# An eight-core decoder: the second sequence's scans and projection moved up to the first bounce, and half of the distances loaded earlier

## The chip, the cores and the metric

The program runs on all 8 cores of one Trainium2 chip. Each core runs the same instructions on its own order of the eight sequences. The metric is the device time in microseconds of the slowest core. A core has a matrix engine (PE, with its weight loads shown apart as PEld), a vector engine (DVE), a scalar engine (ACT), a general engine (POOL) and a queue that issues transfers (SP). Each of them works through its instructions strictly in the order in which they are written; semaphores tie them together.

## The reference

Eight sequences of 256 tokens with 128 features pass through two layers. The part that matters here is the first half of layer 0, which every core computes for all eight sequences, since routing to experts with limited places needs every sequence's choice:

```python
x = x + _L0_attn_ref(_layernorm(x), W, b, Wd)            # gated linear recurrence, 256 states
x = x + _L0_xattn_ref(_layernorm(x), ctx, ctx, dist, ...)  # 16 heads, scores + -log(dist) * |scale|
x = x + _L0_ffn_ref(_layernorm(x), ...)                   # 8 experts, 2 a token, limited places
# layer 1: linear attention, mLSTM cross attention, 8 experts
```

The recurrence is `h_t = f_t * h_(t-1) + i_t * g_t` along the tokens (the reference writes it as a scan over logarithms). The cross attention takes its queries from the result of the recurrence, its keys and values from a context, and adds the logarithm of a 256 by 256 matrix of distances to the scores of every head.

## The kernel before

Each core puts its own sequence first (sequence 0 of its order) and then takes the other seven. Three kinds of work belong to each sequence k:

- `rnn(k)`: layer norm of x (lines 1396 to 1406 and 1386 on DVE, the root on POOL at 585), the turn and the gate products on PE (916, 924), three pairs of tanh on ACT (711), two small products on POOL (618, 621), the best candidate and the input on DVE (1413, 1508), two scans on DVE (1513), the output product on PE (933) and the sum into x (1516). The first sequence has its own copy of these steps in `opening` (1440, 1444, 1457).
- `proj(k)`: layer norm of the new x, keys and values on PE (938, 942), the key copy on ACT (761), the values on DVE (1528, `v_pad`), the turn (916), router logits and queries on PE (1020, 1021), the query copy on ACT (766), and a cut of queries and keys into three bf16 parts: DVE 1545, POOL 631, DVE 1548, POOL 634. POOL then scales the distances (637).
- attention in 16 units of two heads: scores on PE (1037), bias and minimum on DVE (1572), exponentials on ACT (787), turns on PE (1056), copies on ACT (774) or DVE (1555), weighted values on PE (1078).

The scores contract over 72 rows: nine pairs of parts by eight features. To get the parts from their layout into those rows they go to device memory and back, which is called the bounce: the parts are written (`bounce_q`, `bounce_k`, lines 486, 487, 497 and, for the first sequence, 534), SP waits for the landing, and six reads (line 483, `spread`) fill `qr` and `kr`. Attention of a sequence cannot start before its `kr` has landed. On SP, all transfers are issued from one list: behind the bounce of the second sequence come 1 MB of expert weights (507, 508) and 1 MB of `later_pack`.

The logarithms of the distances are taken on ACT in two halves of four sequences (`take_logs`, 718 to 721). `load_dist(0)` loads the first 1 MB at the start. `load_dist(1)` loads the second 1 MB; in front of it SP waits for a semaphore.

The order on each engine is not written out by hand. Every piece of work yields a due time in units of one sequence's attention, and `side_by_side` merges the pieces of all generators by these times, engine by engine, when the program is built. Attention's unit u is due at u/16. Steps of the opening have a time in microseconds, which `open_at` turns into units; so have the steps of the second sequence's `rnn(1)`, by the table `SECOND_RNN`. `proj(k)` is due at `k - 1.33 + step - PROJ_AHEAD[k]`. A due time says nothing about when an instruction runs, only what it stands behind. The two calls:

```python
def open_at(us):
    return (us - OPENING_US) / SLOT_US
def proj_at(k, step):
    return k - 1.33 + step - (PROJ_AHEAD[k] if k < len(PROJ_AHEAD) else 0)
```

Of the kernel before, what the change touches and what calls it, by code (L numbers as in the profile page):

```python
# [47 lines left out]
EARLY_EXPERTS = 5  # L48

RNN_AHEAD = (None, None, -0.01)  # L50
PROJ_AHEAD = (None, -0.25, -0.08)

OPENING_US, SLOT_US = 29.0, 27.0

SECOND_RNN = {0.05: 7.6, 0.08: 7.7, 0.11: 7.8, 0.19: 10.5, 0.22: 9.7, 0.25: 11.3, 0.27: 11.8, 0.285: 12.2, 0.3: 8.9,
              0.36: 17.0, 0.375: 17.4, 0.42: 12.7, 0.435: 13.1, 0.45: 17.9, 0.465: 18.3, 0.55: 15.4, 0.565: 15.8,
# [60 lines left out]
def decoder(nc, a, out):  # L117
    with ExitStack() as ctx:
# [3 lines left out]
        def sig(name, per):  # L122
            return Signal(nc, ctx, name, per)
# [6 lines left out]
        def packed(name, parts):  # L130

            tile = sb(name, [P, sum(columns(shape) for _, shape in parts)])
            views, at = [], 0
            for _, shape in parts:
                v = tile[:, at:at + columns(shape)]
                views.append(v.rearrange("p (a b) -> p a b", b=shape[1]) if len(shape) == 2 else v)
                at += columns(shape)
            return tile, views
# [120 lines left out]
        ctx_tok = sb("ctx_tok", [P, NT, MH, MD + 1])  # L259
        rows = scratch(0, 8, S, rows=MH)  # L260
        ig, fsum, fmin, fabs, fln, fcum, _, _ = (rows[:, i] for i in range(8))
        umax = umax_t[0:MH, :]
        u36 = sb("u36", [36, S])
# [48 lines left out]
        rnn_tanh = sig("rnn_tanh", 3)  # L312
# [4 lines left out]
        rnn_y = sig("rnn_y", 1)  # L317
# [89 lines left out]
        def proj_at(k, step):  # L407
            return k - 1.33 + step - (PROJ_AHEAD[k] if k < len(PROJ_AHEAD) else 0)

# [54 lines left out]
        def _(sp):  # L464
# [8 lines left out]
            def load_ctx(k):  # L473
                if k >= 2:
                    sp.wait_ge(kv_psum.sem, kv_psum.at(k - 2, 1))
                sp.dma_start(ctxT_f[:, k % 2], a["ctxT"][k]).then_inc(ctxf_loaded[k % 2].sem, 16)
# [33 lines left out]
            def load_dist(part):  # L510
                for k in range(part * SLOTS // 2, (part + 1) * SLOTS // 2):
                    sp.dma_start(nb[:, k], a["dist"][k]).then_inc(dist_loaded[part].sem, 16)
# [7 lines left out]
            load_dist(0)  # L520
            setup_load(sp, att_pack[:], a["att_pack"], weights_in)
            load_ctx(1)
            sp.wait_ge(rnn_y.sem, 1)
            load_dist(1)

            sp.wait_ge(k_cut, PARTS)
# [1430 lines left out]
```

## Time and profile before

| what | value |
|---|---|
| median of 3 runs | 346.3 us (345.19 to 346.8) |
| the profiled execution's own time | 348.29 us |
| its span on the slowest core, core 4 | 346.6 us |
| span of the other cores | 341.2 to 344.0 us |
| PE busy | 311.4 us, 90% of the span |
| ACT, DVE, POOL busy | 71%, 68%, 20% |
| mean of all transfers | 86 GB/s |

Spans and timelines below are of core 4, in microseconds from its first instruction. The profiled execution lies 2.0 us above the median of the timed runs. The share of PE is a mean over stages: the page's 40 slices of 8.7 us show PE at 8, 8, 4, 9, 8 and 6 tenths in the slices between 9 and 61 us, and mostly at 9 tenths from 61 to 260 us. The granted clock in the same picture is below full in the slices from 26 to 43 us and from 52 to 78 us.

### The profile page before, as it was taken

How to read it: one execution, taken by the hardware profiler on the slowest of the kernel's cores; microseconds unless marked ns; L12 is line 12 of the kernel's file. 1: busy time of each engine (PE TensorE's matmuls, PEld its weight loads, DVE VectorE, ACT ScalarE, POOL GpSimd, SP SyncE). 2: the span in 40 equal slices, each digit the busy share in tenths (PEclk: the TensorE clock that was granted, in tenths of full speed). 3: DMA queues.
4: the chain of work that ended last, by engine and by line, in shares of the span. 5: the costliest groups of instructions: out<-in, count | busy, mean ns of one | idle time of the engine just before them, and what ended most of it. 6: DMA issues, size and time to landing. Idle time of an engine off the chain costs nothing.

```text
span 346.6 us, 8399 instructions; the slowest of 8 cores (341.2 to 346.6 us)
## 1 busy us (share of the span) xinstructions
PE 311.4 (90%) x2821; PEld 250.9 (72%) x2821; DVE 233.9 (68%) x973; ACT 244.4 (71%) x560; POOL 69.6 (20%) x95
## 2 busy tenths in 40 slices
PE   2884986799999999999999999999998898988996
PEld 1673764577677777787787787778876686777996
DVE  3463675638998987989996988776672685554212
ACT  1774485779999989989989988998893250405451
POOL 5141141214224114115026014000000040130000
PEclk9998798879999999999999999999999999999999
DMA  6456116953923813912502602684040000000000
GB/s 188 150 175 151 26 39 140 208 178 73 223 59 113 209 33 84 223 48 61 139 3 61 140 2 62 144 237 124 2 122 3 0 0 0 2 0 2 2 2 15
DMA packets 26679, 29.83 MB, mean 86 GB/s; under 512 B 2876, under 2 KB 21700, under 8 KB 25428
## 3 DMA queue, kind: packets, MB, share of 16 engines
q1 hardware_dynamic: 26636, 29.29, 33.4%
q8 instruction: 23, 0.38, 0.5%
q14 instruction: 20, 0.16, 0.2%
HBM read 24.95 MB, written 4.33 MB: 84 GB/s over the span
## 4 chain that ended last, share of the span: by engine, by line
PE 60%; DVE 12%; DMA 9%; issue 8%; ACT 7%; SPq 2%; POOL 1%; DVEq 0%; POOLq 0%; ACTq 0%
PE bank L1056 12%; PE bank L1141 8%; PE bank L1078 7%; PE bank L1037 5%; PE bank L924 5%; PE bank L1327 4%; ACT prob L787 4%; DMA kr<-bounce_k 3%; PE bank L1160 3%; DMA bounce_k<-qk_p 2%; PE bank L911 2%; DVE mix L1572 2%; PE bank L916 2%; PE bank L933 2%; DVE mix L1413 1%
## 5 line engine op out<-in xcount | busy, mean ns | idle before, releaser
L787 ACT ACTIVATE prob<-mix,mneg 128x256 f32<-128x256 f32 x256 | 120.4, 510 | 15.2 <-DVE mneg L1572 15.1
L1572 DVE CUSTOM_DVE_ANT_0 mix<-bank,nb 128x256 f32<-128x256 f32 x256 | 97.2, 418 | 25.5 <-PE bank L1037 20.8
L1056 PE MATMUL bank<-rnn_pack,prob 128*128 128x128 f32 x512 | 82.6, 285 | 0.1
L774 ACT COPY pT<-bank 128x512 f32<-128x512 f32 x112 | 65.0, 580 | 9.9 <-PE bank L1056 9.4
L1056 PEld LDWEIGHTS bank<-rnn_pack,prob 128*128 128x128 f32 x512 | 58.8, 144 | 15.3 <-issue 12.4
L1037 PE MATMUL bank<-kr,qr 72*128 72x256 bf16 x256 | 50.6, 280 | 3.4 <-DMA kr<-bounce_k 2.5
L1078 PE MATMUL bank<-pT,v_pad 128*32 128x128 f32 x1024 | 42.1, 283 | 3.1 <-ACT pT L774 2.9
L1078 PEld LDWEIGHTS bank<-pT,v_pad 128*32 128x32 f32 x1024 | 24.7, 110 | 19.0 <-issue 11.4
L1037 PEld LDWEIGHTS bank<-kr,qr 72*128 72x128 bf16 x256 | 24.9, 101 | 10.6 <-DMA kr<-bounce_k 2.8
L1141 PE MATMUL bank<-w_down,hid 128*128 128x128 f32 x256 | 31.2, 276 | 0.0
L911 PE MATMUL bank<-idle_zeros 128*128 128x256 f32 x120 | 29.9, 398 | 1.0 <-ACT y_exp L834 1.0
L1141 PEld LDWEIGHTS bank<-w_down,hid 128*128 128x128 f32 x256 | 30.2, 192 | 0.5
L924 PE MATMUL bank<-n_rnn_xnT,rnn_pack 128*128 128x256 f32 x96 | 29.4, 418 | 1.1 <-ACT n_rnn_xnT L703 1.1
L911 PEld LDWEIGHTS bank<-idle_zeros 128*128 128x128 f32 x120 | 22.8, 197 | 4.6 <-ACT y_exp L834 1.1
L711 ACT ACTIVATE mix<-bank,b_rnn_half 128x256 f32<-128x256 f32 x48 | 20.8, 474 | 5.2 <-PE bank L924 5.1
L893 ACT ACTIVATE hid<-bank,later_pack 128x256 f32<-128x256 f32 x32 | 13.1, 476 | 11.9 <-PE bank L1327 11.7
L1572 DVE DVE_READ_ACCUMULATOR2_ANT mneg<- 128x1 f32 x256 | 21.2, 83 | 0.0
L924 PEld LDWEIGHTS bank<-n_rnn_xnT,rnn_pack 128*128 128x128 f32 x96 | 17.6, 211 | 3.4 <-ACT n_rnn_xnT L703 1.7
L631 POOL TENSOR_TENSOR mix<-mix,qk_p 128x512 f32<-128x512 f32 x7 | 8.1, 1163 | 54.9 <-DVE qk_p L1545 54.9
L933 PE MATMUL bank<-wd_rnn,mix 128*128 128x128 f32 x64 | 10.0, 304 | 10.0 <-DVE mix L1513 9.7
L1850 DVE SCALAR_TENSOR_TENSOR x_e<-bank,gate,x_e 128x128 f32<-128x128 f32 x16 | 4.9, 347 | 20.2 <-PE bank L1141 20.2
L703 ACT COPY n_rnn_xnT<-bank 128x256 f32<-128x256 f32 x10 | 3.8, 378 | 18.9 <-PE bank L916 18.9
(269 smaller groups left out, 451.1 us busy)
## 6 DMA issues: line engine op xcount, KB each, us to landing
kr<-bounce_k SPq DMA_DIRECT2D x24, 192.0 KB
w_up<-in_w_up SPq DMA_DIRECT2D x8, 512.0 KB, 8.6
w_down<-in_w_down SPq DMA_DIRECT2D x8, 512.0 KB, 10.6
qr<-bounce_q SPq DMA_DIRECT2D x21, 192.0 KB
nb<-in_dist SPq DMA_DIRECT2D x8, 256.0 KB, 5.5
bounce_k<-qk_p SPq DMA_DIRECT2D x8, 192.0 KB, 2.5
bounce_q<-qk_p SPq DMA_DIRECT2D x7, 192.0 KB, 2.1
later_pack<-in_later_pack SPq DMA_DIRECT2D x1, 1028.5 KB
```

What stands on the lines that cost most here:

```text
L711: ins = nc.scalar.activation(dst[:, e], gate_bank(k, g)[:, e * S:(e + 1) * S], ACT.Tanh, bias=b_rnn_half[:, g * EH + e:g * EH + e + 1], sc ...
L774: nc.scalar.copy(pT[:, unit % PT_RING], bank[TURN + unit % 2][:]).then_inc(pT_act.sem, 1)
L787: last = nc.scalar.activation(prob[:, unit % PROB_RING, j], sc[:, unit % SC_RING, j], ACT.Exp, scale=-1.0, bias=mneg[:, k % 2, col:col + 1])
L911: nc.tensor.matmul(bank[idle][:, 0:S], idle_zeros[:, 0:P], idle_zeros[:], start=True, stop=True)
L924: ins = nc.tensor.matmul(gate_bank(k, g)[:, half(e)], w_rnn[:, c * P:(c + 1) * P], n_rnn.xnT[:], start=True, stop=True)
L933: last = nc.tensor.matmul(bank[RNN][:, tok(n)], hT[:, e, tok(n)], wd_rnn[:, e], start=(e == 0), stop=(e == EH - 1))
L1037: last = nc.tensor.matmul(bank[SCORE + unit % 2][:, half(j)], qr[:, k % 2, h, tok(qt)], kr[:, k % 2, h, :], start=True, stop=True)
L1056: last = nc.tensor.transpose(bank[TURN + unit % 2][:, tok(NT * j + kt)], prob[:, unit % PROB_RING, j, tok(kt)], ident[:])
L1078: last = nc.tensor.matmul(bank[VALUE][g * GROUP:(g + 1) * GROUP, to:to + P], window, pT[:, unit % PT_RING, tok(NT * j + kt)], start=first, ...
L1141: last = nc.tensor.matmul(to[:, tok(n)], hid[:, e % HID_RING, c, tok(n)], w_down[:, e, c], start=(c == 0), stop=(c == FC - 1))
L1327: last = nc.tensor.matmul(bank[2 * (e % 2) + c2][:, half(c)], w_up[:, e, f:f + P], n_moe.xnT[:], start=True, stop=True)
L1572: last = nc.vector.tensor_tensor_reduce(sc[:, unit % SC_RING, j], bank[SCORE + unit % 2][:, j * S:(j + 1) * S], nb[:, k, qt], 1.0, BIG, AL ...
```

## The change

Two constants of the order and one wait:

```diff
-PROJ_AHEAD = (None, -0.25, -0.08)
-
-OPENING_US, SLOT_US = 29.0, 27.0
+PROJ_AHEAD = (None, -0.10, -0.08)
+
+OPENING_US, SLOT_US = 33.5, 27.0
...
             load_ctx(1)
-            sp.wait_ge(rnn_y.sem, 1)
+            sp.wait_ge(rnn_tanh.sem, 3)
             load_dist(1)
```

With `OPENING_US` at 33.5 every step of the opening and of `rnn(1)` has a due time 4.5/27 = 0.17 units earlier against attention; with `PROJ_AHEAD[1]` at -0.10 `proj(1)` is due 0.15 earlier. `rnn(2)` and all later steps keep theirs. `rnn_tanh` reaches 3 when ACT has taken the last tanh of the first sequence's recurrence; `rnn_y` reached 1 when PE had made that recurrence's output. POOL's and SP's lists hold the same instructions in the same order as before.

On DVE the first place is between the input of the second sequence's recurrence (line 1508) and its sum into x (1516); `n_rnn_stats` is here the norm of the third sequence, which reads `x_in` of sequence 2:

```order
 L1508 SCALAR_TENSOR_TENSOR mix<-mix 128x512
-L1396 BN_STATS n_rnn_stats<-x_in 128x6 x2
 L1513 SCALAR_TENSOR_TENSOR mix<-mix 128x256 x2
-L1402 BN_AGGR n_rnn_mv<-n_rnn_stats 128x2 x2
-L1406 TENSOR_SCALAR n_rnn_ve<-n_rnn_mv 128x2
 L1489 TENSOR_TENSOR spot_wowr<-att_pack,bank 128x12x8
 L1489 TENSOR_TENSOR spot_wowr<-att_pack,bank 128x4x8
```

The third sequence's statistics, which wait for its x, stood in front of the second sequence's scans and now stand behind them.

On DVE the second place begins at the same sum, and shows the new kernel alone, up to attention's first bias and minimum (1572):

```order
L1516 TENSOR_TENSOR x_in<-bank,x_in 128x256
L1396 BN_STATS n_att_stats<-x_in 128x6 x2
L1396 BN_STATS n_rnn_stats<-x_in 128x6 x2
L1402 BN_AGGR n_rnn_mv<-n_rnn_stats 128x2 x2
L1402 BN_AGGR n_att_mv<-n_att_stats 128x2 x2
L1406 TENSOR_SCALAR n_rnn_ve<-n_rnn_mv 128x2
L1406 TENSOR_SCALAR n_att_ve<-n_att_mv 128x2
L1386 TENSOR_SCALAR n_rnn_xn<-x_in,n_rnn_mv,n_rnn_rstd 128x128 x2
L1386 TENSOR_SCALAR n_att_xn<-x_in,n_att_mv,n_att_rstd 128x128 x2
L1528 TENSOR_TENSOR v_pad<-bank,row_pack 128x2x16x8
L1572 ISA mix,mneg<-bank,nb 128x256
```

Both norms and the values now stand ahead of attention's first unit; before, three units (six rows of 1572) stood between them. Behind the values come four units, then 1545, and after two copies and two more units 1548.

On PE the same stretch, from the output product of the second sequence (933); 1037 are attention's scores, 911 products of zeros that keep the engine busy:

```order
 L933 MATMUL bank<-wd_rnn,mix 128x128 x4
+L911 MATMUL bank<-idle_zeros 128x256 x3
+L938 MATMUL bank<-ctxT_f,row_pack 128x256
+L942 MATMUL bank<-row_pack,ctxT_f 128x128 x2
 L1037 MATMUL bank<-kr,qr 128x256 x4
-L911 MATMUL bank<-idle_zeros 128x256 x3
-L916 MATMUL bank<-rnn_pack,n_rnn_xn 128x128 x2
-L938 MATMUL bank<-ctxT_f,row_pack 128x256
-L942 MATMUL bank<-row_pack,ctxT_f 128x128 x2
-L1037 MATMUL bank<-kr,qr 128x256 x2
```

The zeros and the second sequence's keys and values moved from behind the first scores to ahead of them.

## Rows read from the trace of the kernel before

**Rows 1.** The cores: span and mean granted clock.

```profile
core 0: 344.0 us, clock 0.980
core 4: 346.6 us, clock 0.975
```

**Rows 2.** Stretches: length, busy time of each engine, granted clock, DMA share, GB/s.

```profile
13.00:18.00 5.00, 4.04 (x25) 3.23 (x24) 4.27 (x10) 4.93 (x9) 0.00 (x0) 1.00 0.01 2
...
33.00:38.00 5.00, 4.74 (x17) 3.94 (x18) 3.33 (x21) 0.45 (x1) 1.05 (x2) 0.50 0.39 115
...
67.30:94.60 27.30, 26.49 (x256) 20.73 (x256) 19.48 (x88) 22.21 (x53) 6.98 (x8) 0.88 0.66 170
```

**Rows 3.** The chain that ended last, in order of time: start, duration, what.

```profile
16.55 1.14 PE bank L933 x8
20.04 5.41 DMA bounce_k<-qk_p
...
28.37 3.48 DMA bounce_q<-qk_p
...
35.30 1.03 PE bank L1037 x4
...
51.73 2.79 DMA bounce_k<-qk_p
56.52 10.73 DMA kr<-bounce_k
```

**Rows 4.** Timeline of SP: start, duration, the transfers issued.

```profile
17.71 1.75 SPq L512 DMA_DIRECT2D nb<-in_dist  x4
...
25.47 1.43 SPq L483 DMA_DIRECT2D kr<-bounce_k  x3
27.02 0.37 SPq L471 DMA_DIRECT2D x_in<-in_x  x1
...
50.78 0.38 SPq L497 DMA_DIRECT2D bounce_q<-qk_p  x1
```

**Rows 5.** Transfers issued: KB each, median us to landing.

```profile
nb<-in_dist SPq DMA_DIRECT2D x8, 256.0 KB, 5.5
```

**Rows 6.** Timeline of ACT, last tanh pair of the first recurrence.

```profile
12.54 0.84 ACT L711 ACTIVATE mix<-bank,b_rnn_half 128x256 f32<-128x256 f32 x2 [0.81 <-PE bank L924]
```

**Rows 7.** Timeline of DVE, 25 to 56 us; in brackets the idle time before.

```profile
25.98 0.69 DVE L1508 SCALAR_TENSOR_TENSOR mix<-mix 128x512 f32<-128x512 f32 x1
31.29 0.49 DVE L1396 BATCH_NORM_STATS2 n_rnn_stats<-x_in 128x6 f32<-128x128 f32 x2 [4.62 <-DMA x_in<-in_x]
31.70 1.26 DVE L1513 TENSOR_TENSOR_SCAN mix<-mix 128x256 f32<-128x256 f32 x2
...
42.03 0.42 DVE L1528 TENSOR_TENSOR v_pad<-bank,row_pack 128x256 f32<-128x256 f32 x1
...
47.38 0.42 DVE L1545 CAST qk_p<-mix 128x512 bf16<-128x512 f32 x1
47.72 0.42 DVE L1572 CUSTOM_DVE_ANT_0 mix<-bank,nb 128x256 f32<-128x256 f32 x1
...
49.09 0.42 DVE L1548 CAST qk_p<-mix 128x512 bf16<-128x512 f32 x1
...
55.52 0.40 DVE L1572 CUSTOM_DVE_ANT_0 mix<-bank,nb 128x256 f32<-128x256 f32 x1
```

**Rows 8.** Timeline of POOL, 33 to 53 us.

```profile
37.68 0.70 POOL L585 TENSOR_TENSOR n_att_rstd<-n_att_ve,mhalf 128x2 f32<-128x2 f32 x1 [3.57 <-DVE n_att_ve L1406]
...
49.60 1.16 POOL L634 TENSOR_TENSOR qk_p<-mix,qk_p 128x512 bf16<-128x512 f32 x1 [0.55 <-DVE qk_p L1548]
...
52.86 0.62 POOL L621 TENSOR_SCALAR mix<-mix 128x512 f32<-128x512 f32 x1
```

**Rows 9.** Timeline of PE; in brackets the idle time before.

```profile
27.53 0.51 PE L982 MATMUL bank<-wowr,att_pack 128*128 128x8 f32 x4
...
67.30 0.61 PE L1037 MATMUL bank<-kr,qr 72*128 72x256 bf16 x2 [2.52 <-DMA kr<-bounce_k]
```

## The prediction

> **What bounds the kernel now.** I read the stretches first, then the chain that ended last, then the timelines of the engines on it between 13 and 68 us. From 67.3 us on the kernel is bound by PE: in the stretch of the second sequence's attention PE is busy 26.49 of 27.30 us [rows 2], and the later sequences look alike, so only less work for PE would help there. Ahead of 67.3 us it is a chain of waits. The reader is to see it in [rows 3]: the keys of the first sequence are written out (5.41 us to landing), then the queries, first scores at 35.30, then the second sequence's keys at 51.73, whose reads take the last 10.73 us. PE gets to the second sequence's scores 2.52 us before they land [rows 9]. So the end moves with the moment at which attention's second sequence can start, and that is the landing of `kr` at 67.30, or the time at which PE would be there anyway, 67.30 - 2.52 = 64.78, whichever is later.
>
> Two things hold up the way there. On DVE the third sequence's statistics wait 4.62 us for their x and only then, at 31.70, come the second sequence's scans [rows 7], though their input was ready at 25.98 + 0.69 = 26.67; PE stands idle from 28.04 [rows 9] until these scans end. And the second sequence's bounce is issued at 50.78 [rows 4], when POOL has made the last part (49.60 + 1.16 = 50.76, [rows 8]).
>
> **The change, part by part.** Nothing is added or taken away; the sum is made of start times, all on core 4.
>
> The distances. The wait is met when ACT ends the last tanh, 12.54 + 0.84 = 13.38 [rows 6], so SP issues the four loads from 13.4 instead of 17.71 [rows 4]. What they could disturb is not there: from 13 to 18 us the transfer engines moved 2 GB/s [rows 2]. SP is past them at 15.2 and then waits, as before, for the first key parts, so the first bounce is not issued earlier. The last of the four goes out some 1.3 us after the first and has landed by 14.7 + 5.5 = 20.2 (median time to landing, [rows 5]; alone it should be quicker). The bounce's second write at 20.04 therefore finds the engines nearly free. It took 5.41 us beside the distances; the same write took 2.79 at 51.73, beside no load [rows 3]. I take 2.79: landing at 22.83, 2.6 earlier. The other end is no gain, if 5.41 has another cause.
>
> Behind it SP's list moves by the same 2.6: the reads of `kr` from 25.47 to 22.9, x of the third sequence from 27.02 to 24.4 [rows 4], the last write of query parts from 28.37 to 25.8 [rows 3] (its data is cut on DVE ahead of line 1508, so by 25.98 at the latest, which costs 0.2 at most), and the first scores from 35.30 to 32.7. x landed at 31.29, 4.27 after its issue [rows 4, 7]; the same time gives 28.7.
>
> The order on DVE. Line 1508 ends at 26.67, the scans follow at once: 26.7 + 1.26 = 28.0 [rows 7]. PE is through its older work at 27.53 + 0.51 = 28.04 [rows 9] and makes the output, 1.14 at full clock [rows 3]: 29.2. The sum into x takes 0.4 (as 1528, the same size): 29.6. Then come two pairs of statistics (0.49 a pair, [rows 7]) to 30.5, which x, landed at 28.7, does not hold up, and 0.8 for the small steps, an estimate: 31.3. POOL's two roots stand one behind the other at 0.70 each [rows 8]: 32.7. The second pair of normalisations 0.6: 33.3, and the values (1528) to 33.7. Keys and values on PE are made by 31.3, so ACT's key copy does not hold up 1528. Before, 1528 started at 42.03; now at 33.3. Attention's first unit starts at 33.7, and its scores are there since 33.1.
>
> From the values to the first part (1545). Before it was 47.38 - 42.03 = 5.35 us [rows 7]. Now four units and the logits stand between. Two units took 49.09 - 47.72 = 1.37 [rows 7], four 2.8, with the logits 3.1: without any wait 1545 would come at 36.8. But the fourth unit's scores stand on PE behind the third sequence's first gates and the second's queries, and these wait for ACT, which has two turned copies to make between exponentials; I put that wait at 1.6: 38.4. The other end is the old distance, 33.3 + 5.35 = 38.7. I stay near that end, since the same PE and ACT work still stands in front.
>
> From 1545 to 1548 it was 1.71 with two units between; now there are two units and two copies, and the second copy waits for a turn on PE. The ends are 1.7 and twice that, 3.4; I take 3.2: 1548 at 41.6 instead of 49.09, and POOL's last part at 41.6 + 0.42 + 0.1 + 1.16 = 43.3 instead of 50.76. So the bounce goes out 7.5 us earlier, and the rest of POOL's row too: 621, which ended at 52.86 + 0.62 = 53.48 [rows 8] and let the third sequence's scans go, ends at 46.0. ACT's third tanh is due at about 44, so it does not take over that wait.
>
> What is late next. The reads behind the bounce, with the expert weights queued after them, are the same in the same order, and nothing else is in flight: 67.30 - 50.78 = 16.5 us from issue to first scores, so 43.3 + 16.5 = 59.8. PE's own way from the unit at 55.52 [rows 7] to 64.78 is 9.3 us; from 48.0 that makes 57.3. The transfer stays the later one by 2.5 us, as now, and the second sequence's attention starts 67.3 - 59.8 = 7.5 us earlier. All behind it shifts.
>
> PE's clock. PE did nothing between 28.04 and the end of the scans, and from 33 to 38 us it was granted 0.50, the 1.2 GHz level [rows 2]. In the new order it is at work through 31.3 and then waits 1.4 us for the scores' operands; I take full clock. The Trainium skill ("TensorE: Matmul & The Clock Gate", section "HAM oscillation — how this bites in real kernels") says that bursts of products between waits for a transfer keep falling back to the lower clock. By that rule this stretch would run slow again and the time would be that of the third case below; by my reading of the rows it is the first.
>
> **The sum.** 7.5 us off the profiled execution's 348.29 is 340.8. That execution lies 2.0 above the median of the timed runs; off the median, 346.3 - 7.5 = 338.8. The two parts: without the earlier load x lands at 31.29 and the first scores come at 35.3, which puts the first unit at 35.75 instead of 33.7 and leaves 5.4; the load adds 2.1.
>
> **The rivals.**
> 1. The forecast, 338.8.
> 2. The early load buys nothing at the bounce, since 5.41 us was the price of a first write and not of the distances beside it: 5.4 us, 340.9. For it: the 2.79 is from another place of the program. Against it: the loads went out right ahead of the write.
> 3. PE falls to 1.2 GHz again between 33 and 38 us. It was busy 4.74 us there [rows 2], which is 2.4 more than at full clock; if all of it lies on the way to 1545, 7.5 - 2.4 = 5.1, so 341.2. For it: a wait for a transfer stands there again. Against it: that wait is 1.4 us, not 5.
> 4. The waits inside the first four units vanish: 1545 at 36.8 and 1548 1.7 later, so the bounce goes out at 40.2 and the gain is up to 10.5. PE, 9.3 us behind a unit that then waits for ACT's third tanh, takes back part of it: about 336.3.
> 5. No change, 346.3: a later stage takes the gain back. For it: the clock mean of 0.88 in the second sequence [rows 2] shows that it starts with a slow stretch, which a core that now waits longer for `kr` would also get; core 4, the slowest, already has it, core 0 with 344.0 us and 0.980 does not [rows 1]. Against it: PE has only 0.8 us of slack in that stretch.
> 6. Slower: attention now stands behind the third sequence's x. DVE takes its instructions in order, and the statistics that wait for this x stand ahead of the first unit; before, only the second sequence's scans did, and attention followed. From the statistics to 1548 the sum above has 41.6 - 30.1 = 11.5 us, so 1548 comes as late as before if x lands at 49.09 - 11.5 = 37.6, and from there each us costs one; at 40 us the time is 348.7. Against it: x landed at 31.29 with a later issue, and would have to be 13 us on its way instead of 4.3.
>
> **How the numbers follow.** Chances in the order above: 0.52, 0.14, 0.14, 0.10, 0.06, 0.04. A measurement of this kernel can tell about 0.5%, 1.7 us, from no change. Cases 1 to 4 are faster, 0.90; case 5 is the same, 0.06; case 6 slower, 0.04. The range runs from case 4 to beyond case 3, 336.0 to 342.2; cases 5 and 6 and a little of 3 and 4 stay outside.
>
> **What would show it.** In the new profile: SP's loads of the distances at about 13.4 and the reads of `kr` at about 22.9 (case 2 if still past 25); the first scores near 32.7; the scans at about 26.7 with no wait for x in front of them; first unit at 33.7; 1545 near 38.4 and the second bounce near 43.3; first scores of the second sequence near 59.8, with PE waiting for `kr` about 2.5 us. Granted clock between 33 and 38 us decides case 3. I am wrong if DVE still waits for x in front of attention, if the bounce goes out later than 46, or if the reads behind it take much more than 16.5 us.

## The result, and the profile after

The changed kernel takes 341.18 us (median of 4 runs, 340.56 to 344.71) against 346.55 us of the kernel before beside it. The two medians lie 5.4 us apart. The ratio of the runs, with its interval, is 0.9858 [0.9816, 0.9899], which off 346.55 us makes about 4.9 us. Forecast were 7.5 us and 338.8. So the change is faster, clear of the noise though by less than 2%, and by about two thirds of what was expected. The profiled execution took 341.28 us; its slowest core is now core 3, and rows of after are of core 3 where nothing else is said.

The cores, in the columns of [rows 1]:

```profile
core 3: 339.6 us, clock 0.980
core 4: 334.3 us, clock 0.985
```

The first page's PE line, and the granted clock in 40 slices of 8.5 us:

```profile
PE 310.0 (91%) x2821; PEld 249.4 (73%) x2821; DVE 234.8 (69%) x973; ACT 244.5 (72%) x560; POOL 69.6 (20%) x95
PEclk9999589999999999999999999999999999998999
```

PE has the same work as before. The digits 5 and 8 show the clock below full between 34 and 51 us. The stretches, in the columns of [rows 2] (length, busy time of PE, PEld, DVE, ACT and POOL, granted clock, DMA share, GB/s):

```profile
13.00:18.00 5.00, 4.04 (x25) 3.22 (x24) 4.25 (x10) 4.93 (x9) 0.14 (x1) 1.00 0.74 213
28.00:34.00 6.00, 3.36 (x21) 2.93 (x20) 3.90 (x20) 1.12 (x2) 2.08 (x3) 1.00 0.48 112
34.00:36.00 2.00, 1.23 (x9) 0.91 (x10) 1.01 (x5) 0.20 (x1) 0.00 (x0) 0.88 0.70 186
36.00:45.00 9.00, 8.81 (x29) 6.37 (x28) 3.90 (x20) 4.81 (x13) 1.16 (x1) 0.50 0.02 7
60.00:64.00 4.00, 3.42 (x52) 2.58 (x41) 3.51 (x17) 4.00 (x12) 1.28 (x2) 1.00 1.06 301
```

The distances now move between 13 and 18 us, at 213 GB/s, where 2 GB/s were moved before. From 36 to 45 us PE is busy 8.81 of 9.00 us at 0.50, the 1.2 GHz level. The start of the second sequence at 60 us runs at full clock; on core 4 of before the page's clock was low there.

SP's timeline (start, duration, what is issued), which answers to [rows 4]:

```profile
13.42 1.75 SPq L512 DMA_DIRECT2D nb<-in_dist  x4
...
23.42 1.25 SPq L483 DMA_DIRECT2D kr<-bounce_k  x3
...
25.20 1.37 SPq L534 DMA_DIRECT2D bounce_q<-qk_p  x3
...
48.47 0.38 SPq L497 DMA_DIRECT2D bounce_q<-qk_p  x1
```

DVE's timeline, in the columns of [rows 7]:

```profile
26.73 1.27 DVE L1513 TENSOR_TENSOR_SCAN mix<-mix 128x256 f32<-128x256 f32 x2
29.39 0.42 DVE L1516 TENSOR_TENSOR x_in<-bank,x_in 128x256 f32<-128x256 f32 x1 [0.78 <-PE bank L933]
...
33.37 0.42 DVE L1528 TENSOR_TENSOR v_pad<-bank,row_pack 128x256 f32<-128x256 f32 x1
...
41.02 0.42 DVE L1572 CUSTOM_DVE_ANT_0 mix<-bank,nb 128x256 f32<-128x256 f32 x1 [3.62 <-PE bank L1037]
...
41.98 0.42 DVE L1545 CAST qk_p<-mix 128x512 bf16<-128x512 f32 x1
...
46.78 0.42 DVE L1548 CAST qk_p<-mix 128x512 bf16<-128x512 f32 x1
```

The scans no longer wait for an x, and the values come at 33.37 instead of 42.03. Then DVE stands 3.62 us for scores, ahead of 1545. PE's timeline says what PE did meanwhile:

```profile
29.11 1.46 PE L911 MATMUL bank<-idle_zeros 128*128 128x256 f32 x6
...
34.41 0.61 PE L1037 MATMUL bank<-kr,qr 72*128 72x256 bf16 x4 [2.96 <-DMA qr<-bounce_q]
...
36.62 2.07 PE L924 MATMUL bank<-n_rnn_xnT,rnn_pack 128*128 128x256 f32 x4 [0.19 <-ACT n_rnn_xnT L703]
...
40.19 1.06 PE L1037 MATMUL bank<-kr,qr 72*128 72x256 bf16 x4
...
61.54 0.39 PE L1037 MATMUL bank<-kr,qr 72*128 72x256 bf16 x2 [0.57 <-DMA kr<-bounce_k]
```

The scores that DVE waits for (40.19) stand behind gates and queries, all at the lower clock: four of the third sequence's gate products (924) take 2.07 us here, and 1.03 us at full clock at 17.53 us of the same core. The chain that ended last (start, duration, what), as [rows 3]:

```profile
20.06 3.35 DMA bounce_k<-qk_p
26.14 4.27 DMA bounce_q<-qk_p
...
36.62 2.07 PE bank L924 x4
...
49.42 2.73 DMA bounce_k<-qk_p
54.37 7.13 DMA kr<-bounce_k
```

From the profile of before to that of after the gain is 67.30 - 61.54 = 5.76 us up to the second sequence's first scores, and 1.2 us behind them ((346.6 - 67.30) - (339.6 - 61.54)), where core 4 of before was at the lower clock. That makes the 7.0 us between the two profiled spans; the timed gain is smaller because the execution profiled before lay 2.0 us above its median.

### The profile page after: what moved, and what is told of

It reads as the page before. It is cut to its first block, busy times and chain, and to the rows that moved or that the text cites. A ratio compares the mean times of both kernels' runs of the same rounds, so it can differ in the third digit from the quotient of the medians.

```text
span 339.6 us, 8399 instructions; the slowest of 8 cores (334.3 to 339.6 us)
## 1 busy us (share of the span) xinstructions
PE 310.0 (91%) x2821; PEld 249.4 (73%) x2821; DVE 234.8 (69%) x973; ACT 244.5 (72%) x560; POOL 69.6 (20%) x95
## 4 chain that ended last, share of the span: by engine, by line
PE 60%; DVE 11%; ACT 8%; issue 8%; DMA 7%; SPq 2%; POOL 1%; DVEq 0%; POOLq 0%; ACTq 0%
PE bank L1056 12%; PE bank L1141 9%; PE bank L1078 7%; PE bank L924 5%; PE bank L1037 5%; PE bank L1327 5%; ACT prob L787 4%; PE bank L1160 3%; DMA kr<-bounce_k 2%; DMA bounce_k<-qk_p 2%; PE bank L933 2%; DMA rnn_pack<-in_rnn_pack 2%; ACT pT L774 2%; DVE mix L1572 2%; DVE mix L1413 1%
## 5 line engine op out<-in xcount | busy, mean ns | idle before, releaser
L1056 PE MATMUL bank<-rnn_pack,prob 128*128 128x128 f32 x512 | 81.7, 282 | 0.1
L1056 PEld LDWEIGHTS bank<-rnn_pack,prob 128*128 128x128 f32 x512 | 57.9, 143 | 15.1 <-issue 12.2
L1078 PE MATMUL bank<-pT,v_pad 128*32 128x128 f32 x1024 | 41.3, 278 | 3.1 <-ACT pT L774 3.0
L1078 PEld LDWEIGHTS bank<-pT,v_pad 128*32 128x32 f32 x1024 | 24.4, 109 | 18.7 <-issue 10.7
L924 PE MATMUL bank<-n_rnn_xnT,rnn_pack 128*128 128x256 f32 x96 | 30.4, 429 | 1.3 <-ACT n_rnn_xnT L703 1.3
L911 PE MATMUL bank<-idle_zeros 128*128 128x256 f32 x120 | 28.6, 385 | 1.0 <-ACT y_exp L834 1.0
L911 PEld LDWEIGHTS bank<-idle_zeros 128*128 128x128 f32 x120 | 22.0, 190 | 4.2 <-ACT y_exp L834 1.1
L893 ACT ACTIVATE hid<-bank,later_pack 128x256 f32<-128x256 f32 x32 | 13.5, 472 | 13.2 <-PE bank L1327 13.0
L1327 PE MATMUL bank<-n_moe_xnT,w_up 128*128 128x256 f32 x64 | 16.7, 412 | 0.0
```

What stands on the lines that cost most here:

```text
L893: last = nc.scalar.activation(hid[:, e % HID_RING, 2 * c2 + c], bank[2 * (e % 2) + c2][:, c * S:(c + 1) * S], ACT.Gelu, bias=b_up[:, f:f + 1])
L911: nc.tensor.matmul(bank[idle][:, 0:S], idle_zeros[:, 0:P], idle_zeros[:], start=True, stop=True)
L924: ins = nc.tensor.matmul(gate_bank(k, g)[:, half(e)], w_rnn[:, c * P:(c + 1) * P], n_rnn.xnT[:], start=True, stop=True)
L1056: last = nc.tensor.transpose(bank[TURN + unit % 2][:, tok(NT * j + kt)], prob[:, unit % PROB_RING, j, tok(kt)], ident[:])
L1078: last = nc.tensor.matmul(bank[VALUE][g * GROUP:(g + 1) * GROUP, to:to + P], window, pT[:, unit % PT_RING, tok(NT * j + kt)], start=first, ...
L1327: last = nc.tensor.matmul(bank[2 * (e % 2) + c2][:, half(c)], w_up[:, e, f:f + P], n_moe.xnT[:], start=True, stop=True)
```

## The experiments

The theory to test, A: what is missing of the 7.5 us is PE's lower clock between the first scores and the cuts 1545 and 1548. Against it stands that the new order itself needs that long (its queries and turned copies stand ahead of the scores whatever the clock), that the transfers set it, and that a later stage takes the gain back. Three measures go through all runs, from the timelines of each of the 8 cores in one profiled execution of each run; the medians and ratios are of all its timed executions. The first is the interval from the first scores to the issue of the second bounce (on core 3 of after 48.47 - 34.41 = 14.06 us; forecast 43.3 - 32.7 = 10.6). The second is the start of the second sequence's scores, here as a mean over the cores. The third is what is left from there to the end of the span. The rows after and e0_after are one kernel and have one ratio. Scores stand at line 1037 in the two kernels and up to eight lines further down in some experiments.

| run | interval, us | second sequence's first scores | to the end | median, us | ratio to before |
|---|---|---|---|---|---|
| before | 15.0 to 16.2 | 65.9 | 276.2 to 279.3 | 346.55 | 1 |
| after | 13.0 to 14.1 | 60.0 | 276.3 to 280.3 | 341.18 | 0.9858 [0.9816, 0.9899] |
| e0_after | 10.7 to 11.0 on three cores, 12.8 to 14.0 on five | 59.6 | 276.3 to 280.1 | 342.67 | 0.9858 [0.9816, 0.9899] |
| e3_fill | 10.70 to 10.73 | 57.8 | 277.3 to 279.4 | 340.67 | 0.9816 [0.9779, 0.9852] |
| e4_fill_gaps | 10.80 to 10.82 | 58.3 | 276.5 to 281.1 | 341.08 | 0.9813 [0.9778, 0.9849] |
| e1_order | 13.0 to 14.3 | 63.6 | 276.3 to 278.0 | 345.24 | 0.9974 [0.995, 0.9999] |
| e2_load | 15.1 to 16.0 | 63.8 | 276.3 to 278.3 | 344.82 | 0.9944 [0.9917, 0.9971] |
| e5_fill_both | 10.71 to 10.73 | 58.4 | 277.9 to 279.9 | 340.09 | 0.981 [0.9786, 0.9834] |
| e6_q_first | 10.72 to 10.73 | 58.2 | 276.2 to 279.5 | 340.81 | 0.983 [0.9805, 0.9856] |
| e7_before_fill | 13.4 on two cores, 14.9 to 16.3 on six | 65.9 | 276.3 to 279.6 | 347.23 | 1.0002 [0.9966, 1.0038] |
| e8_load_fill | 13.36 to 13.37 | 62.3 | 276.3 to 279.7 | 344.19 | 0.9925 [0.9893, 0.9958] |
| e9_order_fill | 10.7 on three cores, 12.3 to 13.2 on five | 62.8 | 276.2 to 278.0 | 345.09 | 0.9937 [0.9905, 0.9968] |
| e10_tail_fill | 10.70 to 10.72 | 58.5 | 276.2 to 277.1 | 337.49 | 0.9751 [0.9732, 0.977] |
| e11_two_fills | 10.71 to 10.72 | 58.5 | 276.2 to 278.8 | 340.68 | 0.9825 [0.9799, 0.9852] |

**e0_after**: the changed kernel once more, no edit.

> The changed kernel once more, as the measure for the two beside it. Theory A (PE's low clock between 35 and 45 us costs the missing 2.5 us): the granted clock is 0.50 there again on every core, line 1545 near 40 to 42 us, the second bounce 13 to 14 us after the first scores; time 4 to 6 us under the kernel before. Theory B (the order costs it: the queries' products stand ahead of the fourth unit's scores, and the clock hardly matters): the same numbers; this run does not tell them apart.

This run holds a control of its own. Cores 1, 4 and 5 kept the clock, the five others lost it. The stretch from 36 to 42 us, first of core 1, then of core 3:

```profile
36.00:42.00 6.00, 5.18 (x34) 4.25 (x34) 3.70 (x17) 4.73 (x13) 1.16 (x1) 1.00 0.03 9
...
36.00:42.00 6.00, 5.59 (x20) 4.24 (x20) 2.38 (x14) 3.82 (x12) 0.00 (x0) 0.56 0.07 21
```

SP's second bounce of the same two cores:

```profile
44.48 0.38 SPq L497 DMA_DIRECT2D bounce_q<-qk_p  x1
...
47.43 0.38 SPq L497 DMA_DIRECT2D bounce_q<-qk_p  x1
```

In the same 6 us core 1 ran 34 of PE's products and core 3 ran 20. The first scores started at 33.46 and 34.27, so core 1 needs 11.02 us from there to the bounce and core 3 13.16. With the clock kept, the forecast's 10.6 is met to 0.4 us; the order needs no more. DVE's two cuts on core 1:

```profile
39.35 0.42 DVE L1545 CAST qk_p<-mix 128x512 bf16<-128x512 f32 x1
...
42.78 0.42 DVE L1548 CAST qk_p<-mix 128x512 bf16<-128x512 f32 x1
```

They come 5.9 us behind the first scores and 3.4 us behind each other.

**e3_fill** and **e4_fill_gaps**: five products of zeros, which nothing reads (each counts as two in a trace's rows), where PE waits for the scores' operands; e4 also fills three short gaps behind.

```diff
                 values(k)
+                if k == 1:
+                    keep_clock(5, VALUE)
```

> The changed kernel with five more products of zeros (2.3 us) on PE behind the second sequence's values, where PE waited 1 to 3.4 us for the first scores' operands. Theory A: on the cores whose wait was 2 us and longer the clock stays at 1.00 through 35 to 45 us, line 1545 comes some 2 us earlier, the second bounce 2 to 3 us earlier (about 11 us after the first scores), and the time falls by 2 to 2.5 us below that of the changed kernel. Theory B: the bounce comes no earlier; the time is unchanged, or up to 1 us longer on the cores whose wait was shorter than the zeros.

> As e3_fill, and three single products of zeros (0.46 us each) in the gaps behind it: between the two turns, behind them, and behind the third unit's scores. Theory A: if filling the one long wait is not enough, this keeps the clock at 1.00, and the second bounce comes 11 us after the first scores on all cores; 2 to 3 us under the changed kernel. If e3_fill has kept the clock already, this one is up to 0.7 us slower than e3_fill, the part of the singles that does not fit into the gaps. Theory B: slower than the changed kernel by about 1 us.

With the five, the clock is 1.00 from 31 to 50 us on all 8 cores, and the interval is 10.70 to 10.73 us on every one, 3.0 us under the mean of after (13.7). The second sequence starts 2.2 us earlier than in the changed kernel (57.8 against 60.0), and the ratio goes from 0.9858 to 0.9816. By the ratios that is 1.5 us and not the 2 to 2.5 that theory A gave, and their intervals overlap: in the time this step alone is not clear of noise. The three further gaps give nothing more. Some of the gain is given back one stage on, as PE now comes to `kr` earlier than `kr` lands. Core 6 of e3_fill, PE's wait:

```profile
59.14 0.61 PE L1039 MATMUL bank<-kr,qr 72*128 72x256 bf16 x2 [2.63 <-DMA kr<-bounce_k]
```

and the stretch behind it, at the lower clock:

```profile
60.00:64.00 4.00, 4.00 (x31) 3.01 (x30) 1.47 (x8) 2.06 (x6) 0.00 (x0) 0.50 0.92 297
```

This is what the prediction's fifth case named: a core that waits longer for `kr` starts its second sequence slowly. Cores 3, 5 and 6 of e3_fill do. It costs part of the gain, not all of it.

**e1_order** and **e2_load**: each part of the change alone (the two constants of the order with the old wait; the new wait with the old constants).

> The two constants of the order alone; SP still waits for the first recurrence's output before the second half of the distances. By the prediction's sum: the first bounce's keys land 5 us and more after their issue as before, first scores near 35.3, x of the third sequence near 31.3 is waited for by DVE ahead of the first unit, and 5.4 of 7.5 us of the forecast stay, scaled to what was measured (4.9) about 3.5 us under the kernel before. Theory A (low clock): PE waits longer for the first scores than with the earlier load, so the clock falls on every core and the gain is 2 to 3 us. Rival: the two parts only work together, because the load decides both x and the scores; then this one is no faster than before.

> The earlier load alone, in the old order. By the prediction's sum: the first bounce lands 2 to 2.6 us earlier, x of the third sequence too, so the second sequence's scans start near 29 instead of 31.7, and the time falls by 2.1 to 2.6 us. Theory A: PE is idle for 2.6 us less in front of the scans, the clock may stay up, and the gain is up to 4 us. Rival: 5.41 us is the price of a first write; then nothing moves.

The order alone gives 0.26%, the load alone 0.56%, both together 1.42%. By the forecast the order was the larger part (5.4 of 7.5 us). In e1_order PE waits 3.8 to 6.3 us in front of the first scores, as these still come at 36.3 in the mean, and then works at 0.50 for 10 to 14 us, up to 45 to 49 us: the interval shrinks from 15.6 to 13.8 us in the mean only. Its 0.9 us are far from the sum's 3.5 and from theory A's 2 to 3, and nearest to the rival, by which the parts only work together. In e2_load the first scores come 2.0 us earlier (33.7 against 35.7), near the 2 to 2.6 of its sum, and the interval stays at 15.8. Its rival, that nothing moves, falls, and so does A's hope that the clock may stay up: it fell on all eight cores.

**e5_fill_both** and **e6_q_first**: e3_fill with four products in front of the second sequence's first scores; and e3_fill with SP's writes of query parts and its load of x ahead of the reads of `kr`.

```diff
                     elif u == 0:
+                        if k == 1:
+                            keep_clock(4, ROUTE)
                         pe.wait_ge(qr_in.sem, qr_in.at(k - 1, qr_in.per))
```

```diff
-            sp.wait_ge(k_out, 32)
-            spread(kr, bounce_k, 1, 0, first_qr[0])
             load_x(2)
...
                 sp.dma_start(bounce_q[part], qk_p[:, 0, part]).then_inc(q_out, 16)
+            sp.wait_ge(k_out, 32)
+            spread(kr, bounce_k, 1, 0, first_qr[0])
```

> As e3_fill (five products of zeros behind the second sequence's values), and four more products of zeros (1.8 us) on PE in front of the second sequence's first scores, where e3_fill's slowest cores waited 1.7 to 2.6 us for the reads of the keys and then ran at 0.50 for 4 us. Theory: e3_fill gained 3 us at the second bounce and gave 1 to 1.5 us back to the clock behind the longer wait; here the clock stays at 1.00 on cores that wait no longer than the zeros, and the slowest core ends 1 to 1.3 us under e3_fill. Rival: the end is set by the landing of the keys alone, the clock behind it costs nothing since other engines hold the second sequence up anyway: no change against e3_fill, or up to 1.8 us slower where the keys land early.

> As e3_fill, and on SP the first sequence's three writes of query parts (and x of the third sequence) issued ahead of the reads of the key rows. It asks why the query parts landed 4.3 us after their last write in the changed kernel, where the sum had 3.5. Theory C (the writes stand behind the reads of the key rows in the same queue): they now land within 3 us, and the first scores come at most 1 us earlier, because the reads of the key rows are later. Theory D (eight cores share the memory at that moment): they still take about 4.3 us, and the first scores come later by the later key reads, 1 us or more. Time within 1 us of e3_fill either way.

In e5_fill_both the clock is full from 54 to 64 us too, but the zeros hold the scores up: they start at 58.4, 0.6 us later than in e3_fill, and the two times can't be told apart. In e6_q_first the query parts land 2.8 us behind their last write in the mean, and 4.3 in e3_fill; theory C's 3 us is kept on six of eight cores, and D's 4.3 is not. SP comes to the reads of `qr` at 27.3 us in the mean and not at 29.1 as in e3_fill, but the first scores are no earlier (33.7 in the mean, 33.3 in e3_fill). The reads of `qr` now go out right behind those of `kr`, and from their issue to the scores it is 6.4 us in the mean and not 4.2 (on core 0 26.23 to 32.97, and 30.02 to 34.27 in e3_fill). Which transfer goes first is worth nothing here.

**e7_before_fill**, **e8_load_fill**, **e9_order_fill**: zeros for the kernel before (ten products ahead of the second sequence's output product), for the load alone (five there, four behind) and for the order alone (ten behind the values).

```diff
                 last.then_inc(fold_psum, 1)
+                keep_clock(10, VALUE)
```

> The kernel before, with ten more products of zeros (4.6 us) on PE in front of the second sequence's output product, where PE was idle for 4 to 5.7 us and then ran at 0.50 from 33 to 39 us and longer. With e8 and e9 this repeats all four cases (neither part, load, order, both) at the full clock. Theory A (the clock is worth the same in every order): clock 1.00 from 33 to 42 us, second bounce 2 to 3 us earlier than in the kernel before, time 1.5 to 2.5 us shorter. Theory E (the low clock hurts only the new order, in which the queries' products stand ahead of the scores): the clock is full and the time moves by less than 0.7 us.

> The earlier load alone, with five products of zeros in front of the second sequence's output product and four behind it. The load alone gave 0.56%. Theory A: clock 1.00, 3.5 to 4.5 us under the kernel before; if so, and e3_fill stays at 6.4, the order is worth 2 to 3 us once the clock is full. Theory E: 2 to 2.5 us under the kernel before, and the order is worth 4.

> The order alone, with ten products of zeros behind the second sequence's values, where PE waited 3.5 to 5 us for the first scores' operands and then ran at 0.50 for 9 us. The order alone gave 0.26%. Theory A: clock 1.00 up to 46 us, second bounce 11 us after the first scores (13.5 without the zeros), time 3 to 4 us under the kernel before. Theory E: the same here, as this is the new order. Both fall if the bounce stays 13 us behind the first scores at full clock.

Only e8_load_fill kept the clock on all cores in this interval. In e7_before_fill six cores lost it behind the zeros, in e9_order_fill five. So e7's time, which didn't move, and e9's are no test of the clock's worth; the cores are. The stretch from 36 to 42 us in e7_before_fill, first of core 3, then of core 0:

```profile
36.00:42.00 6.00, 5.59 (x36) 4.46 (x35) 4.41 (x25) 4.45 (x12) 1.37 (x2) 1.00 0.12 36
...
36.00:42.00 6.00, 5.43 (x18) 4.42 (x19) 2.78 (x16) 1.29 (x3) 1.37 (x2) 0.50 0.12 36
```

and their second bounce:

```profile
49.17 0.38 SPq L497 DMA_DIRECT2D bounce_q<-qk_p  x1
...
52.86 0.38 SPq L497 DMA_DIRECT2D bounce_q<-qk_p  x1
```

The first scores started at 35.80 and 36.57, so the intervals are 13.37 and 16.29; the spans of the two cores are 339.6 and 344.4 us. Over all runs the intervals fall into four groups:

| interval, us | clock kept | clock lost |
|---|---|---|
| old order (before, e2, e7, e8) | 13.36 to 13.37, ten cores | 14.9 to 16.3 |
| new order (after, e0, e1, e3, e5, e6, e9 to e11) | 10.70 to 11.02 | 12.3 to 14.3 |

In e4_fill_gaps, with three more zeros on the way, the interval is 10.80 to 10.82. The new order is worth 2.65 us at full clock, and the clock 1.5 to 2.9 us in the old order and 1.6 to 3.6 in the new. Theory E, by which the clock matters in the new order alone, falls for the interval. The time doesn't decide between the two: e8_load_fill gained 2.6 us (interval 1.5 to 3.7), where A had 3.5 to 4.5 and E 2 to 2.5. On five of its cores PE reaches the second sequence's scores with no wait for `kr`: there PE itself is late, and an earlier bounce is worth less. The rows show one reason why, which the zeros didn't touch. Behind the second bounce PE waits for the third sequence's scans ahead of its output product (933), here on core 4 of before and on core 3 of after:

```profile
55.74 1.18 PE L933 MATMUL bank<-wd_rnn,mix 128*128 128x128 f32 x8 [3.08 <-DVE mix L1513]
...
53.43 1.13 PE L933 MATMUL bank<-wd_rnn,mix 128*128 128x128 f32 x8 [1.09 <-DVE mix L1513]
```

That wait is 3.1 us on every core of the four runs in the old order, and the clock fell to 0.50 between 51 and 59 us on 31 of these 32 cores, on all eight of e8_load_fill too. In the ten runs of the new order it is 1.0 to 1.1 us on every core, and the clock stayed full there up to the wait for `kr`. In e8_load_fill the second sequence started 1.5 us earlier than with the load alone (62.3 against 63.8); for the new order, from after to e3_fill, it was 2.2.

**e10_tail_fill** and **e11_two_fills**: from the second sequence's first scores to the end cores took 276.2 to 281.1 us in all these kernels. The trace shows one more fall of the clock in that stretch on nearly all cores, between 291 and 315 us, in layer 1. Three products more stand there in e5_fill_both (e10) and in e3_fill (e11).

```diff
                 pe.wait_ge(hvar_ready.sem, 1)
-                keep_clock(8)
+                keep_clock(11)
```

> The version with both fills (five products of zeros behind the second sequence's values, four in front of its scores), and three more behind the eight that stand in layer 1 ahead of the last norm's turn, where PE waits 1.63 us near 300 us. From the second sequence's first scores to the end the cores took 276.2 to 280.3 us in all kernels, and the granted clock fell once between 294 and 309 us on nearly all of them, behind that wait. Theory F (the spread behind the second sequence's start is this fall): the clock stays 1.00 there, the stretch from first scores to the end is 276 to 277 us on every core, and the time 1 to 2 us under the same version without the three products (340.09 us, ratio 0.981), ratio 0.975 to 0.978. Rival G (the fall comes from the shorter gaps behind the turn, 0.46 and 0.50 us, and from the dependent small products, which the zeros don't fill): the clock falls as before, ratio 0.980 to 0.983.

> As the run before, but without the four products in front of the second sequence's scores. If the second sequence's start is worth 0.6 us less there but loses the clock after a wait for the keys on some cores, as with the first fill alone (340.67 us, ratio 0.9816, and 340.09, 0.981), both should be within 0.3% of each other here too. Theory F: ratio 0.976 to 0.979. Rival G: 0.981 to 0.984.

PE's timeline of core 6, in e5_fill_both and then in e10_tail_fill: the zeros, the turn behind them, and the first two experts' products:

```profile
293.56 5.73 PE L911 MATMUL bank<-idle_zeros 128*128 128x256 f32 x24
300.92 0.44 PE L916 MATMUL bank<-rnn_pack,n_moe_xn 128*128 128x128 f32 x2 [1.63 <-DVE n_moe_xn L1390]
302.29 5.39 PE L1331 MATMUL bank<-n_moe_xnT,w_up 128*128 128x256 f32 x16
```

```profile
293.68 7.03 PE L911 MATMUL bank<-idle_zeros 128*128 128x256 f32 x30
301.05 0.44 PE L916 MATMUL bank<-rnn_pack,n_moe_xn 128*128 128x128 f32 x2 [0.34 <-DVE n_moe_xn L1390]
302.42 3.70 PE L1331 MATMUL bank<-n_moe_xnT,w_up 128*128 128x256 f32 x16
```

With PE's wait cut from 1.63 to 0.34 us the same 16 products take 3.70 us instead of 5.39; the granted clock from 302 to 306 us is 1.00 and was 0.62. On seven cores the stretch to the end is 276.2 to 276.4 us, and the time is 337.49 us, 0.9751 [0.9732, 0.977]. Theory F holds there, and this is the fastest version of the study, 8.4 us under the kernel before. Core 1 lost the clock at 294 us already, as the zeros ran, which then took 8.29 us and not 7.03; its 16 products still took 3.70 us, and its stretch 277.1. So it matters what the low clock falls on. On core 3 of before too it fell on the zeros, PE's wait behind them shrank to 0.25 us, and the stretch took 276.2 us, where core 0 needed 277.9. In e0_after, e3_fill and e4_fill_gaps cores 0 to 3 were also granted 0.81 for 5 to 9 us between 316 and 328 us; what that cost is in their last column, and no run here tells where it comes from. e11_two_fills missed its 0.3% and F's ratio: 340.68 us and 0.9825 are in G's range, but not by G's cause. On cores 0, 4 and 5 of it, the slowest with 337.9 to 338.5 us, the clock fell between 59 and 65 us, behind waits of 1.8 to 2.1 us for `kr`; near 300 us it fell on cores 0, 2 and 4, there too on the zeros. So the four products in front of the scores, which alone had shown no gain, are worth 0.7% here: the slowest of eight cores sets the time, and three cores that lose the clock hide what the five others gained.

## Why the prediction was right or wrong

- **The load and the first bounce** came as forecast in kind. Loads at 13.42 (13.4), reads of `kr` at 23.42 (22.9). The bounce's second write took 3.35 us there, where I took 2.79; it is still 2.1 us shorter than the 5.41 beside the distances [rows 3]. The second case, by which the load buys nothing at the bounce, falls; e2_load shows the load alone worth 2.0 us at the first scores.
- **The first scores** were mis-sized: 34.41 instead of 32.7. Of the 1.7 us, 0.3 are the later last write of query parts (26.14, not 25.8), behind the late reads above. The query parts took 4.27 us to land and not 3.48, and from their reads' issue to the scores it was 3.98 (34.41 - 30.43) and not 3.43 (35.30 - 31.87, from the profile of before). I had taken the durations of transfers on one core as fixed: in the mean over the cores of before the two were 3.7 and 3.8 us.
- **The order on DVE** was right: scans 26.73 (26.7), sum 29.39 (29.2), values 33.37 (33.3), with no wait for an x ahead of them. The sixth case had no part in it.
- **PE's clock is the step that failed.** I wrote "I take full clock" behind a wait of 1.4 us, and it fell to 0.50 on every core. The wait was 2.96 us on core 3, but a short one would not have been enough: cores 4 and 5 lost the clock behind 1.02 and 0.82 us. The third case had the mechanism but gave it 2.4 us and an end at 38 us. It lasted to 45 us on core 3, and so 1545 came at 41.98 (38.4) and 1548 at 46.78 (41.6). Where the clock was kept, the same step is right: on core 1 of e0_after the 5.9 and 3.4 us stand against 5.7 (38.4 - 32.7) and 3.2. The Trainium skill ("TensorE: Matmul & The Clock Gate", section "HAM oscillation — how this bites in real kernels") says that bursts between waits for a transfer keep falling back to the lower clock. The trace agrees in kind: 0.50 behind the 2.96 us that PE waited for `qr`, and 1.00 on all cores up to the second bounce once e3_fill put work into that wait. The waits of the eight cores were 0.82 to 3.43 us, most of them shorter than those of the page's case.
- **The second bounce** went out at 48.47, 5.2 us later than forecast: 1.7 from the first scores and 14.06 - 10.6 = 3.5 from the interval, of which the clock is 14.06 - 10.7 = 3.4.
- **What is late next**: from bounce to scores it took 61.54 - 48.47 = 13.1 us and not 16.5. Core 4 of before was the outlier: 14.2 to 14.7 us were usual for the others there that waited for `kr`. I carried its 16.5 over, and this error, 3.4 us, hid as much of the one before. PE waits 0.57 us for `kr`, not 2.5. Some 1.3 us of the 3.4 are left when the outlier is taken out, and why the keys landed that much sooner stays open; in e3_fill the same stretch took 13.5 to 15.1 us on the six cores that waited. PE's own way got shorter too, which I had at nothing: on the cores with no wait for `kr` it took 13.8 us in before (core 1) and 12.3 in after (cores 0 and 4), as PE waits 1.0 to 1.1 us and not 3.1 for the third sequence's scans and the clock stays full there.
- **All behind it shifts** held to some 4 us on a single core (276.2 to 280.3 us to the end), and e10_tail_fill shows what made most of these: the clock's falls at the start of the second sequence and near 300 us. With both mended the second sequence starts 65.9 - 58.5 = 7.4 us earlier, near the forecast's 7.5 and by nearly the same terms: in the mean over the cores 2.1 us from the first scores (2.6 forecast), 4.9 from the interval (4.9) and 0.4 from bounce to scores (0). The rest of the 8.4 us is the mended end.
- **The number** lies in the range and next to the third case's 341.2, and that is in part luck. Up to the second sequence's first scores core 3 lost 1.7 and 3.5 us of the forecast, and the shorter way from bounce to scores gave 3.4 back. In the mean over the cores the start came 5.8 us earlier: 2.3 from the first scores, 1.9 from the interval and 1.6 from bounce to scores, where 2.6, 4.9 and 0 were forecast.
- **The two parts** were given 5.4 and 2.1 us. Alone they gave 0.9 (0.26%) and 1.9 us (0.56%). The order's part was sized at full clock, which it doesn't have alone: e1_order's interval is 13.8 and not 10.7. That the two sum to less than both together stays partly open: in e1_order the first scores also came 0.6 us later than before (36.3 against 35.7). Of these 0.5 us are the landing of the query parts, 4.2 us behind their last write in the mean where before has 3.7, and no run settles why.

## What to carry to other kernels

When a change lets PE's small pieces of work start earlier, ask what PE does in the wait that is left in front of them, and price those pieces at the granted clock, not at the full one: the same order of the same products needed 10.7 us here in one clock and up to 14.3 in the other. Where a wait can't be removed, products that nothing reads, placed inside the wait, can keep the clock. Here five did so on all eight cores of e3_fill, and ten in e9_order_fill on three of eight only, so each place has to be looked at. They must end before the data come, and every such place had to be mended here before the time showed it, since the slowest core sets the time. Size a term from several cores and not from the slowest alone: core 4 of before was the slowest through 16.5 us from bounce to scores, and no core of after had more than 13.8.

## What the runs showed of the hardware

I had not expected that cores running the same instructions in the same execution would differ in the clock. In e0_after cores 1, 4 and 5 kept 1.00 behind waits of 1.38, 1.52 and 1.79 us, cores 2, 3, 6 and 7 lost it behind 2.11 to 2.76, and core 0 lost it behind 0.79: the last wait alone doesn't tell. Nor that a chain over four engines would be so exact at full clock: 13.36 to 13.37 us on ten cores of two kernels and 10.70 to 10.73 on all cores of e3_fill, e5_fill_both, e6_q_first, e10_tail_fill and e11_two_fills. Nearly all variation of that interval was the clock's: on cores 1 and 4 of e0_after, which kept it, the interval was 11.0 and 10.9 us.
